# Two of 32 key subtractions per group move from VectorE to GpSimd

### What does this kernel compute?

```python
x = x + cond(x, W0)          # per-sequence 32x32 mix of the tokens
x = x + lora(x)              # base product and a rank-16 adapter
# the attention step, bsz = 64, seqlen = 32, L = 512 cached keys
q = rope(rmsnorm(x @ Wq.T, q_norm_w)); k = rope(rmsnorm(x @ Wk.T, k_norm_w)); v = x @ Wv.T
kc = k_cache[block_table].reshape(bsz, L, HK, D)       # 16 pages of 32 keys
vc = v_cache[block_table].reshape(bsz, L, HK, D)
k_all = concat([kc, k]); v_all = concat([vc, v])        # 544 keys
scores = einsum('bqhd,bkhd->bhqk', q, k_all) * SCALE    # 4 query heads share a key head
probs  = softmax(where(valid, scores, -1e30))
o      = einsum('bhqk,bkhd->bqhd', probs, v_all)
x = x + o.reshape(bsz, seqlen, HQ * D) @ Wo.T
x = x + cond(x, W3)
```

### What does the change do?

GpSimd makes `k_lo` of units 3 and 5 of every group, the fourth and the sixth, at its steps 0 and 2; VectorE leaves these two out. They are counted on a new semaphore, `s_klp`, and the counts of `s_klo` are those of the 30 units left. In GpSimd's step 2 the subtraction stands ahead of the first gather of that step and of the wait that belongs to it.

```diff
+POOL_LOW = (3, 5)
+DVE_LOW = [sum(v not in POOL_LOW for v in range(u)) for u in range(UG + 1)]
...
-        s_khi, s_klo = sem("s_khi"), sem("s_klo")
+        s_khi, s_klo, s_klp = sem("s_khi"), sem("s_klo"), sem("s_klp")
... SyncE, load of the keys of the sequence two ahead
-                        sp.wait_ge(s_klo, g * UG + HK * (k + 1))
+                        if k == 0:
+                            sp.wait_ge(s_klp, g * len(POOL_LOW) + len(POOL_LOW))
+                        sp.wait_ge(s_klo, g * DVE_LOW[UG] + DVE_LOW[HK * (k + 1)])
... GpSimd
+            def split_k(g, u):
+
+                pool.wait_ge(s_khi, g * UG + (u + 1))
+                lo, hi = (k[u % 2].rearrange("p (s t) -> p s t", t=PSIZE) for k in (k_lo, k_hi))
+                nc.gpsimd.tensor_tensor(lo, k_sb[u // HK % 2][:, :, u % HK, :], hi.bitcast(F32), ALU.subtract).then_inc(s_klp, 1)
+
             def step(g, u):
                 fixed = isinstance(g, int)
                 k, m = (u - 10) // HK, (u - 10) % HK
+                if u + 3 in POOL_LOW:
+                    split_k(g, u + 3)
                 if m < 4 and not (fixed and not 2 <= g * BT + k + 2 < B):
... VectorE
-                if not (fixed and n + 3 >= NU):
+                if (u + 3) % UG not in POOL_LOW and not (fixed and n + 3 >= NU):
                     split_k(n + 3, u + 3)
... TensorE
-            def score(n, u, m):
-
-                pe.wait_ge(s_klo, n + 1)
+            def score(g, n, u, m):
+
+                v = u % UG
+                if v in POOL_LOW:
+                    pe.wait_ge(s_klp, (g + u // UG) * len(POOL_LOW) + (POOL_LOW.index(v) + 1))
+                else:
+                    pe.wait_ge(s_klo, (g + u // UG) * DVE_LOW[UG] + (DVE_LOW[v] + 1))
```

More of the change, by code:

```diff
@@ L458, in group @@
                     if last and k == 2:
-                        sp.wait_ge(s_klo, NU - HK)
+                        sp.wait_ge(s_klp, NT * len(POOL_LOW))
+                        sp.wait_ge(s_klo, NT * DVE_LOW[UG] - HK)
                         sp.wait_ge(s_qp, (NU - HK) // 4)
@@ L474, in _ @@
             sp.dma_start(x2r, x2_d[NT - 1]).then_inc(s_x2r, 16)
-            sp.wait_ge(s_klo, NU)
+            sp.wait_ge(s_klo, NT * DVE_LOW[UG])
             sp.wait_ge(s_qp, NU // 4)
@@ L1243, in block_qk @@
                     if last and t == NT - LAG:
-                        score(0, 0, 0)
-            def score(n, u, m):
-                pe.wait_ge(s_klo, n + 1)
+                        score(0, 0, 0, 0)
+            def score(g, n, u, m):
[4 more added lines that the diff above has]
+                    pe.wait_ge(s_klo, (g + u // UG) * DVE_LOW[UG] + (DVE_LOW[v] + 1))
                 if u % 4 == 0:
@@ L1330, in step @@
                 if not (fixed and n + 2 >= NU):
-                    score(n + 2, u + 2, g * (UG // 4) + (u + 2) // 4)
+                    score(g, n + 2, u + 2, g * (UG // 4) + (u + 2) // 4)
                 turn_p(g, u)
@@ L1349, in _ @@
             block_qk(QKB - 1, 1, True)
-            score(1, 1, 0)
+            score(0, 1, 1, 0)
             pe.wait_ge(s_qT, QKB * NT)
```

### What did one profiled run look like?

One profiled execution on the slowest core, in us unless ns is written; L12 is line 12 of the kernel. 1 busy time (PEld: TensorE's weight loads), 2 busy tenths in 40 slices (PEclk: granted clock), 3 DMA queues, 4 the chain that ended last, 5 costly groups with the idle time before them and its releaser, 6 DMA issues.

```text
span 2415.5 us, 56498 instructions
## 1 busy us (share of the span) xinstructions
PE 2274.9 (94%) x15392; PEld 2020.8 (84%) x15392; DVE 1771.1 (73%) x5613; ACT 1597.7 (66%) x4413; POOL 546.5 (23%) x712
## 2 busy tenths in 40 slices
PE   8999999999998999989899999999998999998999
PEld 5688888888888888888888888888888889887777
DVE  3425777777879887878778888788887878886332
ACT  4324666666668877777777777777777778776221
POOL 1003444444442112121121212212112122120000
PEclk9999999999999999999999999999999999999999
DMA  4235333333348677676766767767677677674332
GB/s 164 93 110 165 101 99 111 103 105 101 100 130 303 223 234 237 220 252 222 231 225 226 251 219 237 234 227 249 217 238 232 223 237 236 232 249 171 116 130 100
DMA packets 347991, 456.02 MB, mean 189 GB/s; under 512 B 34538, under 2 KB 280874, under 8 KB 343726
## 3 DMA queue, kind: packets, MB, share of 16 engines
q1 hardware_dynamic: 308430, 315.83, 41.2%
q0 software_dynamic: 36864, 134.23, 16.3%
q10 hardware_dynamic: 2528, 4.29, 0.5%
HBM read 374.53 MB, written 79.69 MB: 188 GB/s over the span
## 4 chain that ended last, share of the span: by engine, by line
PE 66%; issue 12%; DVE 11%; ACT 4%; SPq 2%; another core or an unknown queue 2%; DMA 2%; ACTq 0%; DVEq 0%
PE S L1213 11%; PE oP L1213 11%; PE oP L1289 10%; PE S L1256 9%; PE S L1307 7%; PE bank L1137 5%; DVE k_lo L1002 4%; PE bank L1320 4%; PE oP L1137 3%; DVE regC L1029 2%; PE oP L1167 2%; SPq L379 1%; ACT regC L744 1%; PE oP L1299 1%
## 5 line engine op out<-in xcount | busy, mean ns | idle before, releaser
L1289 PEld LDWEIGHTS oP<-regC,regK 128*128 128x128 f32 x4096 | 541.5, 195 | 36.8 <-issue 4.9
L1289 PE MATMUL oP<-regC,regK 128*128 128x128 f32 x4096 | 551.7, 279 | 1.1
L1017 DVE CUSTOM_DVE_ANT_0 regC<-S,mask 128x544 f32<-128x544 f32 x512 | 368.9, 720 | 189.3 <-issue 185.9
L730 ACT CAST k_hi<-regK 128x544 fp32r<-128x544 f32 x512 | 330.3, 645 | 239.1 <-PE S L1256 116.3
L744 ACT ACTIVATE regC<-regC,nmx 128x544 f32<-128x544 f32 x512 | 386.7, 755 | 1.9 <-DVE nmx L1017 1.7
L1002 DVE TENSOR_TENSOR k_lo<-regK,k_hi 128x544 fp32r<-128x544 f32 x512 | 368.3, 719 | 13.3 <-ACT k_hi L730 10.9
L1256 PE MATMUL S<-k_hi,q_hi 128*128 128x288 f32 (+1 forms) x1024 | 258.4, 334 | 97.1 <-DVE nmx L1017 79.4
L1137 PE MATMUL bank<-ident,regC 128*128 128x128 f32 x2048 | 313.2, 276 | 15.4 <-ACT regC L790 15.4
L790 ACT COPY regC<-bank 128x512 f32<-128x512 f32 x512 | 297.6, 581 | 31.4 <-remote 22.8
L571 POOL TENSOR_TENSOR regC<-regC 128x256 f32<-128x256 f32 x320 | 245.2, 787 | 277.9 <-DVE regC L977 277.9
L550 POOL COPY idx<-idx_all 128x4 int32 (+1 forms) x65 | 29.5, 456 | 1184.1 <-PE oP L1299 1084.5
(11 more groups left out here) (136 smaller groups left out, 4310.7 us busy)
## 6 DMA issues: line engine op xcount, KB each, us to landing
regK<-kT_cache SPq DMA_DIRECT2D x1024, 128.0 KB
qkT_d<-regC SPq DMA_DIRECT2D x160, 256.0 KB
regC<-qkT_d SPq DMA_DIRECT2D x64, 512.0 KB, 7.6
oT_d<-regC SPq DMA_DIRECT2D x64, 256.0 KB
regK<-oT_d SPq DMA_DIRECT2D x16, 1024.0 KB, 5.8
regC<-wqk SPq DMA_DIRECT2D x10, 1024.0 KB, 5.4
v_d<-regC SPq DMA_DIRECT2D x32, 256.0 KB, 2.3
regK<-qkT_d SPq DMA_DIRECT2D x64, 128.0 KB
```

Of the source, the lines that this page charges most:

```text
L730: nc.scalar.copy(k_hi[u % 2].rearrange("p (s t) -> p s t", t=PSIZE), k_sb[b][:, :, h, :]).then_inc(s_khi, 1)
L1017: nc.vector.tensor_tensor_reduce(out=p_sb[u % 4], in0=scores, in1=mask[:], scale=-SCALE, scalar=3e38, op0=ALU.add, op1=ALU.min, accum_out= ...
L1289: last = nc.tensor.matmul(oP[:, at:at + P], v_sb[b][:, m, h * D:(h + 1) * D], pT_sb[u % 2][:, m * P:(m + 1) * P], start=(h < 4 and m == 0) ...
```

### How fast was the old version?

| | |
|---|---|
| time before, median of 3 | 2413.66 us (2408.12 to 2419.99) |
| profiled execution, its own time | 2417.28 us |
| span of its trace | 2415.5 us |
| TensorE busy | 2274.9 us, 94% |
| VectorE busy | 1771.1 us, 73% |
| ScalarE busy | 1597.7 us, 66% |
| GpSimd busy | 546.5 us, 23% |
| TensorE's granted clock, mean | 0.986 |

### What was predicted before the run?

TensorE was taken as busy for most of each step, VectorE close behind, with what ends a step changing within a group. Gains of 0.8 to 7.2 us, taken as 3 us, gave 2411 us, between 2398 and 2427: no change.

### Faster or slower?

Run time went up by 1.9%.

The changed kernel took 2455.0 us (median, 2451.56 to 2467.83) beside 2411.73 us (2396.95 to 2425.07) for the kernel before: a ratio of 1.0186, 95% interval 1.0156 to 1.0215, so it is slower by 1.9%, 43 us. The span of the profiled execution went from 2415.5 to 2447.4 us.

The account below looks back on a forecast made before the run.

Parts of the forecast that it names:

- The sum of what was on VectorE's path: Steps 0 and 2: of 23.0 us of subtractions taken from VectorE, 16 groups gain 0.8 to 7.2 us; 3 us taken.
- a term of 0.4 us for groups without that wait: Step 2, where VectorE does not wait for a score: the subtraction outlasts the score by some 0.4 us, to be gained.
- The step that failed: Step 0: the score ends at 1375.29 and the maximum starts at 1375.34, so 0.05 us to gain per group.
- The named way to the other side: GpSimd's first gather moves later, VectorE's 1.46 us wait doubles in each group: 23.4 us, 2437 us; slower by over 0.5%: 0.17.
- GpSimd's price: GpSimd's subtraction of 544 columns: estimated 1.67 us, unit 5 ready near 1381.96, before the maximum at 1382.47, so costing nothing there.

### Why was the prediction wrong?

**Main cause.** VectorE's loop over the groups lost its place in VectorE's program. The first group is written out ahead of the loop, and it lost its two subtractions as well; so the loop's first instruction moved two places ahead. From then on VectorE stood idle at the top of the loop in each of the 13 turns, 4.2 us on the mean against 0.18 us before, with the score it needed done, and TensorE's wait for VectorE's maxima rose from 79.4 to 121.8 us. Two memsets of one column put ahead of the loop, which move its first instruction back to its old place and change nothing else, took the changed kernel from 1.0186 (1.0125 when it was timed once more) of the kernel before to 0.9923 (0.9895 to 0.9952). One memset, which leaves it one place ahead, gave 1.0128. A difference of one tiny instruction, 2477.34 against 2421.28 us, rules out the arithmetic, the semaphores and the gathers, which are the same in both.

**How the wait became time.** In the profiles the 13 turns grew by 34.8 us: TensorE's idle time by 22.8 us and the busy time of its products by 11.9 us (1111.2 to 1123.1). The second part is the granted clock. In one turn of the changed kernel, whose residual (VectorE's last operation of a group) starts at 1293.84 us, TensorE idled for 3.29 us up to 1299.54; from 1300.7 its granted clock was 0.50, 1.2 GHz, for 3.4 us. Such a stretch began within 10 us behind the start of the residual in 11 of the 13 turns of the changed kernel, and in none of the kernel before. The row has the window, its length, what each engine was busy in it, and then the granted clock:

```profile
1300.70:1304.10 3.40, 3.40 (x18) 3.40 (x17) 2.12 (x8) 1.87 (x4) 1.69 (x2) 0.50 0.69 205
```

**Why it is the bringing in of instructions.** Four things in the traces show it. First, the queue of instructions carried 200 packets in each kernel that waits and 135 in each that doesn't: 65 more, 5 for each of 13 turns. Second, these packets stand right ahead of the waits. In the turn whose residual starts at 1293.84 us one starts at 1294.09, and the loop's first instruction, a register operation, runs at 1295.90, 1.8 us later; the next starts at 1296.83, and the maximum at 1298.75, 1.9 us later. In all 13 turns of the four profiles with the wait (the changed kernel twice, with one memset, and with GpSimd's help in the first group alone) the loop's first instruction runs 1.7 to 2.3 us behind the start of such a packet, and the instruction at the second wait 1.7 to 2.4 us behind the start of another. In the kernels without the wait the first instruction runs 0.7 us or more before the residual ends. These are the jump back and the loop's first instruction, in the kernel before (each ran once, and "1373.7 to 1373.7" is its start, in us):

```profile
L1091 DVEq COMPARE_BRANCH  x1: 56/56/56, 1373.7 to 1373.7; - x1
L1091 DVEq FUSED_REGOPS  x1: 63/63/63, 1374.0 to 1374.0; - x1
```

and in the changed kernel:

```profile
L1105 DVEq COMPARE_BRANCH  x1: 56/56/56, 1292.5 to 1292.5; - x1
L1105 DVEq FUSED_REGOPS  x1: 63/63/63, 1295.9 to 1295.9; - x1
```

The jump to the first instruction took 0.3 us before and 3.4 us after. Third, the second wait falls, in all three kernels that have it, on the place at which the loop began before the change, whatever instruction stands there: the maximum in the changed kernel, a memset with one memset added, the register operation behind the subtraction where GpSimd helps in the first group alone. Fourth, it is the turn that waits: the last pass, which is written out behind the loop, has none (0.0 us in every kernel). So a block of instructions that is brought in as one seems to begin at the loop's old place, and a loop of some 300 instructions that begins one or two ahead reaches into one block more; this is inferred from where the waits fall.

The Trainium skill, in "Runtime: NRT & Kernel Launch", section "Instruction fetch mechanics", says that an engine's instruction memory is filled in blocks of 16 KiB, 256 instructions, and holds two of them for most engines, and that a taken branch to a block outside those two must wait for a fetch. The traces agree on the branch: the first instruction behind the jump runs 1.8 us behind the start of a packet. They do not show that size: the packets are of 8 KB, half of it, and each of the two waits ends behind one packet of its own. How many instructions VectorE keeps, and why five packets more come at each turn, stays open.

**The sum of what was on VectorE's path: right in sign, its size not borne out.** The prediction said that of the 23.0 us of subtractions taken from VectorE little lies on the path, 3 us and at most 7.2 us, since in the first step the score, and in the third a wait, ended last. Most of the 7.2 us is a term of 0.4 us for groups without that wait, which stands in no row; in the kernel before the wait was there in each of the 13 turns (0.78 us at least). With the loop's place put back the ratio was 0.9923 (0.9895 to 0.9952), some 19 us (12 to 26) in favour of the change. That all of this comes from the subtractions is not shown: with GpSimd's two in the first group alone and the loop's place put back the ratio was 0.9968 (0.9940 to 0.9996) too. The profiles leave it as wide: the turn took 92.46 us against 92.73 us in the first profile of the kernel before, 13 x 0.27 = 3.5 us, and against 94.64 us in its second, 28 us, of which 14.5 us is TensorE's products at a higher granted clock (1108.9 us busy against 1123.4).

**The step that failed.** The prediction let the maximum of a group's first step start as soon as its score ends. In the changed kernel it started 4.46 us behind that end in the turn shown (1298.75 against 1294.29), because VectorE's next instructions were not there. The term that was put at nothing is the place of the loop: the prediction counted instructions by their time, and never by their place, and that the change takes instructions out of code ahead of a loop was to be seen in the diff. Nothing in the profile before shows a wait of that kind; the hint that was there was that VectorE's first subtraction of a group followed the residual without a gap.

**The named way to the other side: not it, though a wait did move.** It was that GpSimd's gathers, behind its second subtraction, come later and that VectorE's wait in the third step doubles, to make 2437 us. The first gather of a group did move, from 4.2 us behind the start of the residual (1378.25 against 1374.04) to 10.5 us behind it (1304.36 against 1293.84). But VectorE's wait ahead of the third step's maximum stayed as it was, 1.23 us before and 1.22 us after on the mean of the 13 turns, and ScalarE's "remote" waits in the first quarter of the turns went down, from 25.3 us to 6.6 us. With the loop's place put back, where the first gather stands 7.1 us behind the residual's start (1291.50 against 1284.39), the third step's wait was 0.58 us and the one ahead of the fifth step's maximum 2.33 us, against 0.31 us before: a wait did fall into a later step, and that kernel is still faster than before. What ends that wait the profile does not name.

```profile
1378.25 0.97 POOL L553 DMA_INDIRECT regK<-v_cache,idx  x1 [0.16 <-issue]
...
1304.36 0.99 POOL L559 DMA_INDIRECT regK<-v_cache,idx  x1 [0.16 <-issue]
...
1291.50 1.03 POOL L559 DMA_INDIRECT regK<-v_cache,idx  x1 [0.16 <-issue]
```

These are the first gathers before, after, and with the loop's place put back.

**GpSimd's price.** A subtraction took 1.34 us (median), not the estimated 1.67 us, and TensorE waited for none. It has a price on VectorE that was not counted: the 128x32 normalisation beside the first subtraction of each group took 1.25 us instead of 0.24 us, 1.0 us in each of 16 groups, just ahead of the residual. The kernel with the loop's place put back pays it too, and is not slower for it.

### What carries over to other kernels?

A change that adds or removes instructions ahead of a hardware loop also moves the loop, and that alone was worth 2.3% here; count the engine's instructions up to the loop, look at the first instructions of a turn for idle time that nothing released, and see whether packets of the instruction queue start just ahead of it. To judge what moved work is worth, put the loop back to its old place with a few instructions of no cost and time both; without that the verdict on this change had the wrong sign.

### What did the runs show of the hardware that was not expected?

- A VectorE loop of some 300 instructions waits 4 to 5 us at each turn, or not at all, by whether it begins one or two instructions ahead of one place in the program or on it. The packets that came with it were 65 x 8 KB (1.64 less 1.11 MB), and the instruction that waited ran 1.7 to 2.4 us behind the start of one of them.
- The clock fell behind such a wait: TensorE idled for 3.29 us, and 1.2 us after it had started again its granted clock went to 1.2 GHz for 3.4 us. In the 13 turns the kernel before was 44.4 us at that clock and the changed one 75.1 us, and the same products took 11.9 us longer.
- A GpSimd subtraction of 128x544 with both inputs in SBUF held up a VectorE operation on SBUF for the whole of its length: 1.25 us instead of 0.24 us. The timeline of the changed kernel (start, length, instruction) has both:

```profile
1292.15 1.33 POOL L589 TENSOR_TENSOR k_lo<-regK,k_hi 128x544 fp32r<-128x544 f32 x1 [12.63 <-ACT k_hi L744]
1292.27 1.25 DVE L1042 TENSOR_SCALAR regC<-regC,rinv 128x32 f32<-128x32 f32 x1
```

  GpSimd's ended at 1293.48, VectorE's at 1293.52, just behind it. The Trainium skill, in "SBUF — State Buffer", section "SBUF: two separate sides", calls the port pair that the two engines share an exclusive lock and not a division of bandwidth; these lines agree. The maximum, which reads a PSUM tile, ran beside a GpSimd subtraction in its usual 0.72 us.
- The same kernel took 2412 us on one occasion and 2443 us on two others. In the profile of one of these one kind of wait of ScalarE, about once a sequence, of 0.8 to 3.1 us, that the trace gives no releaser for, had grown by 22 us in 13 turns, and TensorE's granted clock was 0.981 instead of 0.986.
